# Edge-row products of two neighbouring tiles share the four column groups, and ScalarE makes the key one-hots of both halves of the table

## The chip, the cores and the metric

The kernel runs on one core of a Trainium2 chip. The metric is the device time of one execution in microseconds, taken as the median of several. A measurement of a kernel like this one repeats to a few tenths of a per cent: the three runs of the kernel before lie between 1228.31 and 1229.84 us, with a median of 1228.55.

## The reference

A small graph network on 3125 nodes with 16 features each and 103,125 directed edges with 13 features each, the edges sorted by target node. First come two graph convolutions with a residual and a layer norm. Then comes an edge-conditioned network with two rounds of messages and a GRU cell, again with residual and layer norm:

```
w = relu(edge_attr @ fnet_w1 + fnet_b1) @ fnet_w2 + fnet_b2     # one 16 x 16 matrix per edge
for _ in range(2):
    m   = einsum('ei,eio->eo', hx[src], w.reshape(-1, 16, 16))  # a message per edge
    agg = segment_sum(m, dst) / max(deg, 1)                     # summed by target node
    hx  = gru_cell(agg, hx)
```

The 16 x 16 matrix of an edge is never formed. With the 32 hidden values h of an edge, the message is the sum over k and i of h[k] x[i] W2[k, i, :]. So the kernel first sums the outer products of h and x over the edges of one target node, a table of 32 x 16 numbers per node, and multiplies that sum by W2 once.

## The kernel before, in words

The program has five stages: a stage that counts degrees and builds an adjacency matrix from edge tiles, two graph convolutions, and two GRU stages (first gathers at 309 and 767 us). Only the GRU stages are touched. If the edges are not sorted as expected the kernel takes another, slow path (the functions named `general`), which these inputs don't take.

A tile is 128 edges, a chunk is 14 tiles (`CH`), a GRU stage is 58 chunks (`CHUNKS`). The edges of a tile have target nodes within a window of 6 (`WIN`) consecutive nodes, so a chunk has 14 x 6 = 84 slots (`SLOTS`). In each chunk:

- The source rows x of the 128 edges of a tile come in one of two ways. For 6 tiles of an even chunk and 5 of an odd one (`POOL_T`) GpSimd gathers them from a table in DRAM, one indirect DMA a tile (L431), into a ring of four chunks; it asks for chunk c only when the sums of chunk c - 4 are done. For the 8 or 9 other tiles TensorE looks them up (`pick`, L1026): a one-hot of the low part of the source index (128 rows, two halves of the table, `key_hot`) is multiplied by the table in three bf16 parts, and VectorE selects among 13 results with a second one-hot (L731) and adds up (L736). The one-hots are made from a broadcast row of keys (`key_row`, loaded by SP into a ring of four): the half for keys 0 to 127 by VectorE with one comparison (`make_key_hot`, L704), the half for keys 128 to 255 by ScalarE with two activations, |key - n| and relu(1 - that) (`make_high_hot`, L500 and L504). Both are made two chunks ahead.
- VectorE widens the rows (`widen`, L757): each row times the edge's window one-hot, 6 x 16 = 96 columns a tile, the window having been put into PSUM by ScalarE (`copy_window`, L470 and L474).
- TensorE forms the edge-row products (`window_sums`, L1043). The stationary operand is the 128 x 32 hidden rows of a tile; the array is split into four groups of 32 columns, and group q takes four of the 16 features, that is 24 of the 96 columns. A tile so makes four products, one in each group, and a chunk 56. Each f32 product is two matmul instructions in the trace. Behind them come plain sums of the source rows (L1048).
- ScalarE copies the sums out (`copy_sums`, L480). TensorE multiplies them by W2 (`slot_sums`, L1058: four products of 84 columns, one in each group; L1063: the bias), ScalarE copies (`copy_msg`, L486), TensorE turns the result so that slots lie on partitions and adds the four groups (`turn_slots`, L1072), ScalarE copies (`copy_slots`, L492), TensorE places the 84 slots onto 64 nodes with a one-hot from VectorE (`place_slots`, L1079; `make_place`, L748), and VectorE adds them to the accumulator (`add_placed`, L697).

The order on each engine is written out by hand in a function `step` for chunk c; instructions of an engine run in that order and wait on semaphores. ScalarE's step is: one-hot of chunk c + 2 (both activations), slot copy of c - 2, sums copy of c, message copy of c - 1, window of c + 1. TensorE's is: placing of c - 3, lookups of c + 1, turn of c - 2, products and plain sums of c, slot products of c - 1. VectorE's is: key one-hot of c + 2, adding of c - 3, widening of c, place one-hot of c - 1, in the first stage two small one-hots of c + 1 (L709, L715), selecting of c + 1. The key one-hots of a stage's first two chunks are made ahead of its loop in the first stage, and at the end of the first stage for the second.

## Time and profile before

| | us |
|---|---|
| runs | 1229.84, 1228.31, 1228.55; median 1228.55 |
| profiled execution | 1227.3 |
| its span, first to last instruction | 1225.5 |
| TensorE, VectorE, ScalarE, GpSimd busy in the span | 1063.2, 1053.2, 577.8, 610.2 |
| granted TensorE clock, mean of the span | 0.95 of full |

Busy time is a union over instructions, and TensorE's matmuls are pipelined, so that their recorded durations overlap. The time from the start of one group of instructions to the start of the next tells more of them than the mean duration. "Idle before" is the time in which an engine stood still ahead of an instruction, with what released it; "issue" means that nothing in the trace held it. PEld is the weight load of TensorE, and runs beside its matmuls.

### The profile page before, as it was taken

How to read it: one execution, taken by the hardware profiler on the slowest of the kernel's cores; microseconds unless marked ns; L12 is line 12 of the kernel's file. 1: busy time of each engine (PE TensorE's matmuls, PEld its weight loads, DVE VectorE, ACT ScalarE, POOL GpSimd, SP SyncE). 2: the span in 40 equal slices, each digit the busy share in tenths (PEclk: the TensorE clock that was granted, in tenths of full speed). 3: DMA queues.
4: the chain of work that ended last, by engine and by line, in shares of the span. 5: the costliest groups of instructions: out<-in, count | busy, mean ns of one | idle time of the engine just before them, and what ended most of it. 6: DMA issues, size and time to landing. Idle time of an engine off the chain costs nothing.

```text
span 1225.5 us, 63603 instructions
## 1 busy us (share of the span) xinstructions
PE 1063.2 (87%) x25186; PEld 954.6 (78%) x25187; DVE 1053.2 (86%) x1782; ACT 577.8 (47%) x1110; POOL 610.2 (50%) x642
## 2 busy tenths in 40 slices
PE   1888888766799999999999995899999999999984
PEld 1655655566688899999899885798999899989973
DVE  8899999753799999999999993888989999999973
ACT  0677767600444554455454442344455455445531
POOL 0000000000677777777777730777777777777720
PEclk9999899977799999999999995899999999999995
DMA  2222222210333332233233320333233223323300
GB/s 69 72 90 90 90 90 90 86 51 16 106 77 77 80 82 73 73 85 78 73 81 81 73 57 14 85 76 76 73 80 83 73 76 85 73 73 84 79 14 7
DMA packets 74222, 88.53 MB, mean 72 GB/s; under 512 B 17639, under 2 KB 58656, under 8 KB 74144
## 3 DMA queue, kind: packets, MB, share of 16 engines
q1 hardware_dynamic: 53728, 82.15, 21.9%
q0 software_dynamic: 20416, 5.27, 4.9%
q8 instruction: 58, 0.95, 0.3%
q14 instruction: 20, 0.16, 0.0%
HBM read 72.75 MB, written 14.60 MB: 71 GB/s over the span
## 4 chain that ended last, share of the span: by engine, by line
PE 65%; DVE 3%; issue 3%; ACT 0%; DVEq 0%; ACTq 0%
PE psum L1026 41%; PE psum L1043 13%; PE psum L1058 4%; PE psum L1048 2%; PE psum L1167 2%; PE psum L1079 1%; PE psum L1063 1%; PE psum L1072 1%; DVE arena L731 1%; DVE arena L736 1%; DVE arena L757 1%; PE psum L952 0%; DVEq L690 0%; DVE arena L916 0%; PE psum L959 0%
## 5 line engine op out<-in xcount | busy, mean ns | idle before, releaser
L431 POOL DMA_INDIRECT arena<-table_dram,gidx x638 | 610.0, 956 | 563.3 <-DMA table_dram<-rings 356.6
L1026 PE MATMUL psum<-rings,arena 128*128 128x208 bf16 (+1 forms) x5916 | 531.2, 250 | 8.8 <-DVE arena L704 5.1
L1026 PEld LDWEIGHTS psum<-rings,arena 128*128 128x128 bf16 x5916 | 504.5, 98 | 24.6 <-issue 16.4
L731 DVE TENSOR_TENSOR arena<-psum,arena 128x416 f32<-128x416 f32 x522 | 265.6, 560 | 30.0 <-PE psum L1026 23.4
L736 DVE TENSOR_REDUCE arena<-arena 128x128 f32<-128x1664 f32 x116 | 231.4, 1995 | 4.0
L757 DVE TENSOR_TENSOR arena<-arena,psum 128x1344 f32<-128x1344 f32 x116 | 180.2, 1554 | 23.7 <-ACT psum L474 17.2
L1043 PE MATMUL psum<-arena 128*32 128x24 f32 x12992 | 174.2, 193 | 16.2 <-DVE arena L757 4.9
L458 ACT ACTIVATE arena<-psum 128x416 f32 x272 | 146.8, 540 | 61.7 <-ACT arena L458 39.0
L1043 PEld LDWEIGHTS psum<-arena 128*32 128x32 f32 x12992 | 145.2, 109 | 36.9 <-issue 25.2
L480 ACT ACTIVATE arena<-psum 128x420 f32<-128x420 f32 x116 | 60.4, 520 | 232.8 <-PE psum L1048 232.8
L504 ACT ACTIVATE arena<-arena,ones 128x1024 bf16<-128x1024 f16 x116 | 139.4, 1202 | 18.4 <-PE psum L1026 5.7
L500 ACT ACTIVATE arena<-arena,keys 128x1024 f16<-128x1024 f16 x116 | 138.1, 1190 | 8.7 <-issue 8.6
L1001 PE MATMUL psum<-rings 128*128 128x156 bf16 x816 | 111.0, 249 | 4.9 <-DVE carry L676 4.9
L492 ACT ACTIVATE arena<-psum 84x16 f32<-84x16 f32 x116 | 20.8, 179 | 169.1 <-PE psum L1072 169.1
L1001 PEld LDWEIGHTS psum<-rings 128*128 128x128 bf16 x816 | 78.0, 100 | 16.7 <-DVE carry L676 5.0
L995 PE MATMUL psum<-carry,rings 128*128 128x26 bf16 x271 | 54.2, 200 | 35.7 <-ACT arena L458 24.5
L995 PEld LDWEIGHTS psum<-carry,rings 128*128 128x128 bf16 x271 | 27.0, 100 | 64.7 <-ACT arena L458 59.6
L669 DVE TENSOR_TENSOR rings<-iota_l,key_ln 128x1800 bf16<-128x1800 bf16 x68 | 74.1, 1090 | 0.0
L667 DVE TENSOR_TENSOR rings<-iota_h,src_h 128x1536 bf16<-128x1536 bf16 x68 | 65.1, 958 | 8.8 <-PE psum L995 7.2
L1058 PE MATMUL psum<-arena,w2q 128*32 128x84 f32 x928 | 62.0, 323 | 3.0 <-issue 2.1
L972 PE MATMUL psum<-w_blocks,edges_sb 79*128 79x192 f32 x272 | 64.1, 360 | 0.1
L704 DVE TENSOR_SCALAR arena<-arena,keys 128x1024 bf16<-128x1024 f16 x116 | 58.7, 507 | 0.1
(152 smaller groups left out, 841.8 us busy)
## 6 DMA issues: line engine op xcount, KB each, us to landing
arena<-hidden_dram SPq DMA_DIRECT2D x116, 224.0 KB
arena<-keys_dram SPq DMA_DIRECT2D x58, 288.0 KB
arena<-keys_dram SPq DMA_DIRECT2D x58, 256.0 KB
hidden_dram<-fresh SPq DMA_DIRECT2D x68, 192.0 KB, 1.9
arena<-table_dram,gidx POOLq DMA_INDIRECT x638
edges_sb<-in_edge_t SPq DMA_DIRECT2D x68, 78.0 KB
table_dram<-rings SPq DMA_DIRECT2D x4, 200.0 KB, 1.9
fresh<-in_dst SPq DMA_DIRECT2D x1, 408.0 KB
```

Source lines behind the costliest of these rows:

```text
L431: pool.indirect_dma_start(out=xsrc[c % 4][:, j, :], out_offset=None, in_=rows[ph], in_offset=bass.IndirectOffsetOnAxis(ap=gidx[:, t:t + 1] ...
L458: nc.scalar.activation(adj[:, :, ds(first[u], W)], adj_sum[u], ACT.Copy).then_inc(adj_kept, 1)
L500: nc.scalar.activation(key_far[s][:, 0:w], key_row[r][:, 0:w], ACT.Abs, bias=keys[:, 1:2], scale=-1.0).then_inc(key_far_made, 1)
L504: nc.scalar.activation(key_hot[s][:, EC:EC + w], key_far[s][:, 0:w], ACT.Relu, bias=ones[:, 0:1], scale=-1.0).then_inc(high_hot_ready, 1)
L731: nc.vector.tensor_tensor(picked[:, j:j + m, :, :], pick_bank[j // 2][:, 0:m * LOWS * FEAT].rearrange("p (j b f) -> p j f b", j=m, f=FEAT) ...
L736: nc.vector.tensor_reduce(xsrc[r][:, POOL_T[s]:CH, :], picked[:, 0:mine, :, :], AX.X, ALU.add).then_inc(xsrc_ready, 1)
L757: nc.vector.tensor_tensor(xwin[s].rearrange("p (j n i) -> p j n i", n=WIN, i=FEAT), xsrc[r].rearrange("p j (o i) -> p j o i", o=1).to_broa ...
L995: last = mm(adj_sum[u][:, :, 0:1], behind, carry[s][:, u, :], start=True, stop=False, skip_group_check=True)
L1001: last = mm(to, hot_h[s][:, tile // 2, :, tile % 2], hot_l[s][:, tile // 2, :, tile % 2].rearrange("p (l n) -> p l n", n=WIN), start=(firs ...
L1026: last = mm(pick_bank[j // 2][:, at:at + (t1 - t0) * FEAT], key_hot[s][:, a * EC + j * P:a * EC + (j + 1) * P], parts[:, k, t0:t1, :], sta ...
L1043: mm(sum_bank[q * 32:(q + 1) * 32, j * QW:(j + 1) * QW], hidden_ring[r][:, j * HIDDEN:(j + 1) * HIDDEN], win[:, :, q * 4:(q + 1) * 4], sta ...
L1058: mm(slot_bank[r * 32:(r + 1) * 32, 0:SLOTS], w2q[:, r, :], part[:, r, :], start=True, stop=(r > 0), tile_position=(0, 32 * r), skip_group ...
```

## The change

- Edge-row products: an even tile uses column groups 0 and 1, the odd tile behind it groups 2 and 3. Each product takes 8 of the 16 features, 48 columns. A tile makes two products, a chunk 28. The sums take as many PSUM columns as before (7 pairs x 48 = 14 x 24 = 336).
- Slot products: as a partition block now belongs to the even or the odd tile of a pair, W2 is laid out for both (`w2_pair`). There are eight products of 42 columns (`HALF`), two rounds over the four groups; the second round accumulates onto the first. The bias has two products of 42 columns as before. The result has 42 columns with both tiles of a pair on different rows.
- The turn becomes two products, one for the even and one for the odd tiles, into partitions 0 to 63 and 64 to 127, in column groups of 64. Slots then lie on 128 partitions, 44 of them padding; the place one-hot, the copies and the slot constants are widened accordingly, and the padding columns of the message buffers are set to zero once.
- Key one-hots: VectorE's comparison is gone. ScalarE makes the near half (L500 and L504 with the other key column) and the far half, four activations a chunk. In its step the first three (near |.|, near relu, far |.|) stand where the two stood, and the far relu stands behind the slot copy and ahead of the sums copy. TensorE waits for one semaphore in place of two, and SP for one in place of two ahead of loading a key row.

The core of the diff (sizes of constants and host-side layouts are left out):

```diff
@@ sizes @@
+HALF = SLOTS // 2
-QW = WIN * 4
-TW = CH * QW
+QW = WIN * FEAT // 2
+TW = CH // 2 * QW
@@ -353,7 +354,6 @@
 
             def load_keys(g, c, r):
                 if later(c, 4):
-                    sp.wait_ge(key_hot_ready, c + (g * CHUNKS - 3))
                     sp.wait_ge(key_far_made, c + (g * CHUNKS - 3))
                     sp.sem_inc(load_turn, 1)
                 w = (CH - POOL_T[r % 2]) * P
@@ -483,26 +482,31 @@
-                nc.scalar.activation(msg_sb[s], slot_bank[:, 0:SLOTS], ACT.Copy).then_inc(msg_copied, 1)
+                nc.scalar.activation(msg_sb[s][:, 0:HALF], slot_bank[:, 0:HALF], ACT.Copy).then_inc(msg_copied, 1)
...
-                nc.scalar.activation(slots_sb[s], place_bank[0:SLOTS, 0:FEAT], ACT.Copy).then_inc(slots_copied, 1)
...
-            def make_high_hot(g, c, s, r, n):
...
+                nc.scalar.activation(slots_sb[s], place_bank[:, 0:FEAT], ACT.Copy).then_inc(slots_copied, 1)
...
+            def make_near_hot(g, c, s, r, n):
                 w = (CH - POOL_T[s]) * P
                 act.wait_ge(key_row_in[r], (n + g * SLOT_USES[r]) * 16)
-                if later(c, 2):
-                    act.wait_ge(high_hot_ready, c + (g * CHUNKS - 1))
-                nc.scalar.activation(key_far[s][:, 0:w], key_row[r][:, 0:w], ACT.Abs, bias=keys[:, 1:2], scale=-1.0).then_inc(key_far_made, 1)
-                act.wait_ge(key_far_made, c + (1 + g * CHUNKS))
+                if g > 0 or later(c, 1):
+                    act.wait_ge(key_hot_ready, c + g * CHUNKS)
+                nc.scalar.activation(key_far[0][:, 0:w], key_row[r][:, 0:w], ACT.Abs, bias=keys[:, 0:1], scale=-1.0).then_inc(key_near_made, 1)
+                act.wait_ge(key_near_made, c + (1 + g * CHUNKS))
                 if later(c, 2):
                     act.wait_ge(pick_done, pairs_until(g, c) - PAIRS)
-                nc.scalar.activation(key_hot[s][:, EC:EC + w], key_far[s][:, 0:w], ACT.Relu,
-                                     bias=ones[:, 0:1], scale=-1.0).then_inc(high_hot_ready, 1)
+                nc.scalar.activation(key_hot[s][:, 0:w], key_far[0][:, 0:w], ACT.Relu, bias=ones[:, 0:1], scale=-1.0)
+                nc.scalar.activation(key_far[1][:, 0:w], key_row[r][:, 0:w], ACT.Abs, bias=keys[:, 1:2], scale=-1.0).then_inc(key_far_made, 1)
+            def make_far_hot(g, c, s):
+                w = (CH - POOL_T[s]) * P
+                act.wait_ge(key_far_made, c + (1 + g * CHUNKS))
+                nc.scalar.activation(key_hot[s][:, EC:EC + w], key_far[1][:, 0:w], ACT.Relu, bias=ones[:, 0:1], scale=-1.0).then_inc(key_hot_ready, 1)
@@ -519,15 +523,18 @@
                         if g == 0:
-                            make_high_hot(0, 0, 0, 0, 1)
-                            make_high_hot(0, 1, 1, 1, 1)
+                            for c in range(2):
+                                make_near_hot(0, c, c, c, 1)
+                                make_far_hot(0, c, c)
                         copy_window(g, 0, 0)
 
                         def step(c, s, r, n):
                             if within(c, 2):
-                                make_high_hot(g, c + 2, s, (r + 2) % 4, n + (r + 2) // 4)
+                                make_near_hot(g, c + 2, s, (r + 2) % 4, n + (r + 2) // 4)
                             if later(c, 2):
                                 copy_slots(g, c - 2, s)
+                            if within(c, 2):
+                                make_far_hot(g, c + 2, s)
                             copy_sums(g, c, s)
@@ -695,13 +703,6 @@
-            def make_key_hot(g, c, s, r, n):
-                dve.wait_ge(key_row_in[r], (n + g * SLOT_USES[r]) * 16)
-                if later(c, 2):
-                    dve.wait_ge(pick_done, pairs_until(g, c) - PAIRS)
-                w = (CH - POOL_T[s]) * P
-                nc.vector.tensor_scalar(key_hot[s][:, 0:w], key_row[r][:, 0:w], keys[:, 0:1], None, ALU.is_equal).then_inc(key_hot_ready, 1)
 
@@ -808,6 +809,9 @@
                     nc.vector.memset(sum_bank[:, TW:TW + SLOTS], 0.0)
+                    if ph == GRU1:
+                        for s in range(2):
+                            nc.vector.memset(msg_sb[s][:, HALF:P // 2], 0.0)
@@ -840,8 +844,6 @@
                         link_fast(last)
                     else:
                         def step(c, s, r, n):
-                            if within(c, 2):
-                                make_key_hot(g, c + 2, s, (r + 2) % 4, n + (r + 2) // 4)
                             if later(c, 3):
                                 add_placed(g, c - 3, 1 - s, window_first(c - 3))
                             widen(g, c, s, r, n)
@@ -1016,7 +1013,6 @@
 
             def pick(g, c, s):
                 pe.wait_ge(key_hot_ready, c + (1 + g * CHUNKS))
-                pe.wait_ge(high_hot_ready, c + (1 + g * CHUNKS))
                 for j in range(CH - POOL_T[s]):
                     if j % 2 == 0 and later(c, 1):
                         pe.wait_ge(picked_low, pairs_until(g, c) + (j // 2 + 1 - PAIRS))
@@ -1039,9 +1035,10 @@
                 for j in range(CH):
                     win = xwin[s][:, j * WIN * FEAT:(j + 1) * WIN * FEAT].rearrange("p (n i) -> p n i", i=FEAT)
-                    for q in range(4):
-                        mm(sum_bank[q * 32:(q + 1) * 32, j * QW:(j + 1) * QW],
-                           hidden_ring[r][:, j * HIDDEN:(j + 1) * HIDDEN], win[:, :, q * 4:(q + 1) * 4],
+                    for half in range(2):
+                        q = j % 2 * 2 + half
+                        mm(sum_bank[q * 32:(q + 1) * 32, j // 2 * QW:(j // 2 + 1) * QW],
+                           hidden_ring[r][:, j * HIDDEN:(j + 1) * HIDDEN], win[:, :, half * 8:(half + 1) * 8],
                            start=True, stop=True, tile_position=(0, 32 * q))
@@ -1053,14 +1050,14 @@
-                part = sums_sb[s][:, 0:TW].rearrange("p (m r) -> p r m", r=4)
-                for r in range(4):
-                    mm(slot_bank[r * 32:(r + 1) * 32, 0:SLOTS], w2q[:, r, :], part[:, r, :], start=True, stop=(r > 0),
-                       tile_position=(0, 32 * r), skip_group_check=True)
-                to = slot_bank[0:32, 0:SLOTS].rearrange("p (j e n) -> p e j n", e=2, n=WIN)
+                part = sums_sb[s][:, 0:TW].rearrange("p (m r) -> p r m", r=FEAT // 2)
+                for r in range(FEAT // 2):
+                    q = r % 4
+                    mm(slot_bank[q * 32:(q + 1) * 32, 0:HALF], w2q[:, r, :], part[:, r, :], start=(r < 4), stop=(r > 4),
+                       tile_position=(0, 32 * q), skip_group_check=True)
                 plain = sums_sb[s][:, TW:TW + SLOTS].rearrange("p (j e n) -> p e j n", e=2, n=WIN)
                 for e in range(2):
-                    last = mm(to[:, e, :, :], b2_rows[:, e, :], plain[:, e, :, :], start=False, stop=True,
+                    last = mm(slot_bank[0:32, 0:HALF], b2_rows[:, e, :], plain[:, e, :, :], start=False, stop=(e == 1),
                               tile_position=(0, 0), skip_group_check=True)
                 last.then_inc(slotted, 1)
@@ -1069,7 +1066,10 @@
-                mm(place_bank[0:SLOTS, 0:FEAT], msg_sb[s], fold[:, :], start=True, stop=True).then_inc(slot_turned, 1)
+                for e in range(2):
+                    last = mm(place_bank[e * 64:(e + 1) * 64, 0:FEAT], msg_sb[s], fold[:, e * FEAT:(e + 1) * FEAT],
+                              start=True, stop=True, tile_position=(0, 64 * e))
+                last.then_inc(slot_turned, 1)
```

## Rows read from the trace of the kernel before

**Rows 1.** The page, part 1: busy microseconds, share of the span, instructions of each engine.

```profile
PE 1063.2 (87%) x25186; PEld 954.6 (78%) x25187; DVE 1053.2 (86%) x1782; ACT 577.8 (47%) x1110; POOL 610.2 (50%) x642
```

**Rows 2.** Busy us by stretch: stretch, length, PE, PEld, DVE, ACT, POOL, clock, DMA share, GB/s.

```profile
360.00:720.00 360.00, 348.80 (x9792) 325.67 (x9780) 343.24 (x578) 180.12 (x354) 268.22 (x279) 1.00 0.32 78
800.00:1180.00 380.00, 366.17 (x10186) 343.33 (x10187) 345.02 (x503) 191.41 (x371) 278.33 (x294) 1.00 0.30 76
...
775.00:1000.00 225.00, 213.71 (x5836) 199.99 (x5835) 203.62 (x294) 108.77 (x208) 170.29 (x180) 0.99 0.30 75
```

**Rows 3.** The chain of waits from 360 to 720 us, shares by line.

```profile
by line: PE psum L1026 62.8%; PE psum L1043 19.7%; PE psum L1058 5.3%; PE psum L1048 3.9%; issue 3.2%; PE psum L1079 2.2%; PE psum L1063 1.6%; PE psum L1072 1.3%
```

**Rows 4.** Line 757 in each stage: duration min/median/max, first and last start.

```profile
L757 DVE TENSOR_TENSOR arena<-arena,psum x58: 1536/1555/1558, 328.8 to 734.5; 128x1344 f32<-128x1344 f32 x58
...
L757 DVE TENSOR_TENSOR arena<-arena,psum x58: 1535/1555/1557, 780.4 to 1189.2; 128x1344 f32<-128x1344 f32 x58
```

**Rows 5.** Line 431, the gathers, in each stage; same columns.

```profile
L431 POOL DMA_INDIRECT arena<-table_dram,gidx x319: 938/944/1234, 309.3 to 718.7; - x160
...
L431 POOL DMA_INDIRECT arena<-table_dram,gidx x319: 938/944/2101, 767.4 to 1172.8; - x160
```

**Rows 6.** TensorE's timeline in one chunk: start, time, line, shape, count.

```profile
603.26 0.25 PE L1072 MATMUL psum<-fold,arena 128*84 128x16 f32 x2
603.44 1.45 PE L1043 MATMUL psum<-arena 128*32 128x24 f32 x110
...
605.21 0.49 PE L1058 MATMUL psum<-arena,w2q 128*32 128x84 f32 x8
605.49 0.33 PE L1063 MATMUL psum<-arena,b_rows 128*32 128x42 f32 x4
605.66 0.28 PE L1079 MATMUL psum<-arena 84*16 84x64 f32 x2
```

**Rows 7.** The same in a chunk without a stall.

```profile
723.81 1.12 PE L1043 MATMUL psum<-arena 128*32 128x24 f32 x110
724.75 0.18 PE L1048 MATMUL psum<-arena 128*32 128x12 f32 x1
```

**Rows 8.** Weight loads in the chunk of group 6; idle time before them in brackets.

```profile
603.44 0.69 PEld L1043 LDWEIGHTS psum<-arena 128*32 128x32 f32 x69
604.32 0.48 PEld L1043 LDWEIGHTS psum<-arena 128*32 128x32 f32 x42 [0.19 <-issue]
```

**Rows 9.** VectorE's groups, 360 to 720 us: busy, mean ns of one, idle before.

```profile
L704 DVE TENSOR_SCALAR arena<-arena,keys 128x1152 bf16<-128x1152 f16 x25 | 12.9, 516 | 0.0
L704 DVE TENSOR_SCALAR arena<-arena,keys 128x1024 bf16<-128x1024 f16 x25 | 12.3, 494 | 0.0
```

**Rows 10.** ScalarE's groups in the same stretch.

```profile
L504 ACT ACTIVATE arena<-arena,ones 128x1152 bf16<-128x1152 f16 x25 | 31.4, 1256 | 2.9
L500 ACT ACTIVATE arena<-arena,keys 128x1152 f16<-128x1152 f16 x25 | 31.0, 1240 | 0.0
L504 ACT ACTIVATE arena<-arena,ones 128x1024 bf16<-128x1024 f16 x25 | 28.7, 1149 | 3.0
L500 ACT ACTIVATE arena<-arena,keys 128x1024 f16<-128x1024 f16 x25 | 28.5, 1141 | 5.6 <-issue 5.6
L480 ACT ACTIVATE arena<-psum 128x420 f32<-128x420 f32 x51 | 26.5, 520 | 98.9 <-PE psum L1048 98.9
...
L492 ACT ACTIVATE arena<-psum 84x16 f32<-84x16 f32 x51 | 9.1, 179 | 66.5 <-PE psum L1072 66.5
```

**Rows 11.** ScalarE's timeline behind the first GRU stage.

```profile
750.18 1.28 ACT L553 ACT_TABLE_LOAD   x1
760.02 0.90 ACT L553 ACTIVATE arena<-arena 128x800 f32<-128x800 f32 x1 [8.56 <-DVE arena L920]
```

**Rows 12.** TensorE's timeline at the first lookup.

```profile
319.17 6.06 PE L1026 MATMUL psum<-rings,arena 128*128 128x208 bf16 x41 [5.08 <-DVE arena L704]
```

**Rows 13.** The page, part 6: a table store; KB, us from issue to landing.

```profile
table_dram<-rings SPq DMA_DIRECT2D x4, 200.0 KB, 1.9
```

More of the change, by code:

```diff
@@ L86, in gnn_kernel @@
         sums_sb = [carve(TW + SLOTS) for s in range(2)]
-        msg_sb = [carve(SLOTS) for s in range(2)]
-        slots_sb = [carve(FEAT, SLOTS) for s in range(2)]
-        place = [carve(SPAN, SLOTS) for s in range(2)]
+        msg_sb = [carve(P // 2) for s in range(2)]
+        slots_sb = [carve(FEAT) for s in range(2)]
+        place = [carve(SPAN) for s in range(2)]
         x1 = carve(NT * FEAT).rearrange("p (t f) -> p t f", f=FEAT)
@@ L540, in _ @@
                         if g == 0:
-                            make_high_hot(1, 0, 0, 0, 1)
-                            make_high_hot(1, 1, 1, 1, 1)
+                            for c in range(2):
+                                make_near_hot(1, c, c, c, 1)
+                                make_far_hot(1, c, c)
                 with act.Else():
```

51 lines of the change are left out of this document (24 added, 27 removed).

## Prediction

> **What bounds the kernel now.** I read the page's engine shares first: TensorE is busy 87% of the span, VectorE 86%, ScalarE 47%, GpSimd 50% [rows 1]. Two engines near full say nothing of which one sets the end, so next come the two GRU stages, the only place that the change touches. In the middle of each, TensorE and VectorE are busy for 96 and 93% of 740 us, and GpSimd for 74% [rows 2]. The chain of waits through the first stage decides: 360 us of it lie on TensorE to the last percent, 62.8% in the key lookups of line 1026, 19.7% in the edge-row products of line 1043 [rows 3].
>
> A chunk's length comes from the widening (line 757), which runs once per chunk: the first stage has 58 from 328.8 to 734.5, so (734.5 - 328.8) / 57 = 7.12 us a chunk; the second (1189.2 - 780.4) / 57 = 7.17 [rows 4]. TensorE's 7.12 us are by those shares [rows 3]: lookups 4.47, products 1.40, slot products (L1058) 0.38, plain sums (L1048) 0.28, stalls ("issue") 0.23, placing (L1079) 0.16, bias (L1063) 0.11, turn (L1072) 0.09.
>
> GpSimd is the hidden second. It makes 319 gathers a stage whatever the other engines do, and where it isn't held back it makes 180 in 225 us, 1.25 us each [rows 2]: 319 x 1.25 = 399 us. It took from 309.3 to 718.7 and from 767.4 to 1172.8 [rows 5], 409 and 405 us. It is ahead of the others by the four-deep ring of gathered rows, no more.
>
> **Window products (gain).** A chunk has 56 products of 24 columns, each two instructions: 112. They become 28 products of 48 columns: 56 instructions, same columns in all. In a chunk without stall the 112 take 724.75 - 723.81 = 0.94 us [rows 7], 8.4 ns each; the other 0.46 of the mean 1.40 is stalling: after 69 weight loads the queue is idle for 0.19 us with nothing to wait for [rows 8]. Bounds for the new 56. If only the count matters, 56 x 8.4 = 0.47. If columns matter, each group streams 7 products x 2 x 48 = 672 columns. The bias product gives the quick rate: four instructions of 42 columns in one group from 605.49 to 605.66, 1.0 ns a column, so 0.67 us. The slot product gives the slow one: two of 84 columns per group from 605.21 to 605.49, 1.67 ns a column, so 1.12 us [rows 6]. The bias product reads runs of six neighbouring elements, the slot product single elements four apart; the new window product reads runs of eight, so I take the row with runs, 0.67. The stall goes with it, as 56 loads end before the 69th. Gain 0.73 (ends 0.93 and 0.28).
>
> The trace gives the two rates but not their reason. The Trainium skill ("SBUF — State Buffer", section "Door 1: The DMA port swizzle") says that SBUF is read in 16-byte lines and that each access which crosses to another line is penalised. By that rule single elements 16 bytes apart pay and runs of eight don't, which again gives 0.67; the measured 1.67 against 1.0 ns agrees, but no row shows four groups reading runs of more than four.
>
> **Slot products, bias, turn (cost).** Four products of 84 columns over four groups become eight of 42 in two rounds: 168 columns per group as before, at the slow rate 0.28 by the timeline [rows 6], 0.38 in the chain. Their elements now lie eight apart, not four. I keep 0.38; ends 0.17 (quick rate) and 0.76 (twice the step, twice the cost). The bias stays at four instructions of 42 columns: nothing. The turn gets a second product: 0.09 more by its share in the chain. It also stands in a new 64-column grouping between 128-wide lookups and 32-wide products. The present turn with its change to the 32-wide grouping takes 603.44 - 603.26 = 0.18 us [rows 6], so one more change costs between 0 and 0.18; with the product I take +0.18 (ends 0.09 and 0.27).
>
> A rule speaks against this edit: the Trainium skill ("TensorEngine Tiling (Array Packing)", section "Key Properties") says that changing the tiling mode, not just the tile, drains TensorE. By it the upper end, +0.27, is the price, and the sum below would be 0.09 a chunk more on TensorE, still under GpSimd's pace; the 0.18 us ahead of the products is the only row that bears on it.
>
> TensorE after: 7.12 - 0.73 + 0.18 = 6.57 a chunk, 6.62 in the second stage.
>
> **VectorE's one-hot goes.** 25 of 516 and 25 of 494 ns in 50 chunks [rows 9], 0.50 a chunk. VectorE is busy 343.24 us in 360 / 7.12 = 50.6 chunks, 6.79 each, and 345.02 / 53.0 = 6.51 in the second stage [rows 2]; it falls to 6.3 and 6.0, under TensorE. The two memsets of padding run once. Without this edit TensorE's gain would have stopped at 6.79.
>
> **ScalarE takes two more instructions** of the kind of lines 500 and 504: (1256 + 1240 + 1149 + 1141) / 2 = 2390 ns a chunk [rows 10]. It is busy 180.12 / 50.6 = 3.56, so 5.95 of 6.6. Each of the two goes where it now waits: the near half (1.2) before the slot copy, which waits 66.5 / 51 = 1.30 for the turn; the far half's second instruction (1.2) between slot copy and sums copy, which waits 98.9 / 51 = 1.94 for the plain sums [rows 10]. The second wait also shrinks by the 0.73 that the products save: 1.94 - 1.20 - 0.73 = 0.01. So ScalarE just arrives in time, and I cost it nothing; queued behind it are the sums copy and the window that the widening waits for. Were it late, that time would be VectorE's and at last TensorE's. SP loses a wait: key rows are asked for chunks ahead, nothing.
>
> At the ends: the first lookup now waits 5.08 us, released by VectorE's one-hot [rows 12]; it will wait for ScalarE's four instructions, at most 1.2 later. The second stage's first one-hots, four more of 1.2, run behind the first stage: the table load starts at 750.18 and the sigmoid at 760.02 [rows 11], a cover of 8.6 us for 4.8. Nothing.
>
> **The sum.** TensorE alone would bring the last widening from 734.5 to 328.8 + 1.2 + 57 x 6.57 = 704.5, and from 1189.2 to 780.4 + 57 x 6.62 = 1157.7. What is late next is the gather. First stage: 309.3 + 399 = 708 at the unhindered pace, 719 at the present one; I take 712, as some gathers in this stage run long beside small VectorE work that stays. Landing costs about 1.9 us by the table store [rows 13], so 714: 20.5 us gained. Second stage: 767.4 + 399 + 1.9 = 1168: 21 us. What follows the last chunk stays. The profiled execution took 1227.3 us (span 1225.5), so 1227.3 - 41.5 = 1185.8; the runs' median lies 1.25 above it, 1187; one more for a first chunk that starts later: **1188 us**, 3.3% less. GpSimd as the bound makes this firm: TensorE may cost 0.2 more than 6.57 and little changes.
>
> **Rivals.**
> A. The products stream at the slow rate, since four groups read at once (for: the only row with four groups and many columns; against: the present products move 96 columns in 4 x 8.4 ns, 0.35 ns each, where the slow rate gives 0.42). TensorE then takes 6.57 + 0.45 = 7.02, 0.10 a chunk saved: 114 x 0.10 = 11 us, 1217.
> B. Slower: strided reading decides, and its cost grows with the step. Products 1.12, slot products 0.76, turn +0.27: 7.12 - 0.28 + 0.38 + 0.27 = 7.49, 114 x 0.37 = 42 us more, 1271. It turns to loss where the slot products and the turn cost more than the products save; with the slot products alone at 0.76 and the products at 0.67 it doesn't. For: the 1.67 ns; against: the lookups' share doesn't move, and the step of 4 has only one row.
> C. The change does not do what it is for: ScalarE's waits cannot be filled, as the sums copy stands behind an instruction of 1.2 us and the widening behind the copy. 5.95 busy and about 1.2 of wait left is 7.15: no change, 1227 to 1231. Against: the two waits are each as long as what is put there.
> D. GpSimd's pace itself improves without VectorE's 16-bit one-hot: below 1181. For: gathers of up to 1234 ns against a median of 944 [rows 5]; against: that kind needs the first stage only.
>
> **How the numbers follow.** Forecast (1181 to 1200) 0.66, A with what lies between (1200 to 1222) 0.17, C 0.04, B 0.08, D 0.05. A measurement of this kernel tells 0.2% (2.5 us) from no change. Faster: 0.66 + 0.17 + 0.05 = 0.88; same 0.04 from C; slower 0.08 from B. The range reaches over the forecast and to A's value and leaves B, C and D out, 0.17, with a little of A: 1181 to 1218.
>
> **What would show it.** L1043 has 56 instructions a chunk and its first-to-next distance is near 0.7 us without a stall; L1058 has 16 and keeps 0.28 to 0.38; the first and last widening lie 6.7 us a chunk apart; GpSimd's waits for the plain sums vanish and the widening or the products wait for gathers; ScalarE is busy near 85% in the stages, with hardly any wait before the sums copy. A last gather still at 718 and 1172, or a widening that waits for ScalarE, would make it wrong.

## The result and the profile after

The changed kernel takes 1185.53 us (median of four runs, 1181.81 to 1186.13) beside 1228.43 of the kernel before (four runs in the same comparison): a ratio of 0.9667, 95% interval 0.9636 to 0.9698, 3.3% less. Forecast were 1188 us. The profiled execution of after is the fastest of its four (1181.81 us, span 1180.0); its rows are read against before's span of 1225.5.

Line numbers of after lie one to nine below those of before: gathers L430, copies L479 (sums) and L491 (slots), widening L758, lookups L1022, products L1040, plain sums L1045, slot products L1056, bias L1060, turn L1070, placing L1079. First the page, part 1, engine shares, to set against [rows 1]:

```profile
PE 999.3 (85%) x19850; PEld 894.5 (76%) x19851; DVE 995.2 (84%) x1668; ACT 827.8 (70%) x1342; POOL 603.7 (51%) x642
```

TensorE has 5336 instructions fewer: 116 chunks x 46, and that is 56 products less, 8 slot products and 2 turns more. VectorE is 58 us lighter (116 x 0.50), ScalarE 250 us heavier. Of the span, TensorE and VectorE are still at 85 and 84%, two points less each; which engine sets the end is not to be seen here. The chain of waits says it, by line, first for 360 to 690 us, then for 780 to 1130:

```profile
by line: POOL arena L430 41.5%; PE psum L1022 23.8%; issue 18.8%; PE psum L1040 4.1%; DMA arena<-table_dram,gidx 2.4%; PE psum L1056 1.8%; PE psum L1070 1.2%; ACT arena L499 1.1%; ACT arena L509 1.1%; ACT arena L504 1.1%; PE psum L1045 1.0%
...
by line: POOL arena L430 50.4%; issue 20.8%; PE psum L1022 10.2%; DMA arena<-table_dram,gidx 8.1%; PE psum L1040 3.8%; DVE arena L758 3.6%; PE psum L1056 0.9%; PE psum L1045 0.8%; PE psum L1070 0.5%; PE psum L1079 0.3%; PE psum L1060 0.3%; 
```

Before, GpSimd did not appear in this row at all [rows 3]; now its gathers and "issue", most of which is the 0.30 us between one gather and the next, are 60 to 71%. The widening and the gathers of the two stages, for [rows 4, 5]; under each row what the widening waited for:

```profile
L758 DVE TENSOR_TENSOR arena<-arena,psum x58: 1554/1555/1556, 329.4 to 711.3; 128x1344 f32<-128x1344 f32 x58
...
  DMA arena<-table_dram,gidx: 11.7, 9
...
L758 DVE TENSOR_TENSOR arena<-arena,psum x58: 1544/1555/1556, 755.5 to 1144.4; 128x1344 f32<-128x1344 f32 x58
...
  DMA arena<-table_dram,gidx: 45.6, 30
...
L430 POOL DMA_INDIRECT arena<-table_dram,gidx x319: 940/944/1127, 308.8 to 706.8; - x160
...
L430 POOL DMA_INDIRECT arena<-table_dram,gidx x319: 940/944/1306, 742.2 to 1139.7; - x160
```

A chunk takes 381.9 / 57 = 6.70 and 388.9 / 57 = 6.82 us (7.12 and 7.17). The gathers take 398.0 and 397.4 us, 1.25 each from end to end: nothing holds them back. Nine widenings of the first stage wait for them and thirty of the second. The first stage starts with a lead: the gathers of its first chunk end 13 us ahead of the first widening. No widening waits for a gather before chunk 30; up to there a chunk takes 6.50 us, TensorE's pace, and behind it 6.93.

Where the 45.5 us of span went: 22.7 from first gather to last widening of the first stage (425.2, 402.5), 19.6 in the second (421.8, 402.2), 2.0 between the last widening and the next stage's first gather (32.9, 30.9), 0.5 ahead and 0.7 behind.

TensorE's timeline in two chunks of after, for [rows 6]:

```profile
404.84 0.29 PE L1070 MATMUL psum<-fold,arena 128*64 128x16 f32 x4
405.07 0.82 PE L1040 MATMUL psum<-arena 128*32 128x48 f32 x56
405.70 0.46 PE L1045 MATMUL psum<-arena 128*32 128x12 f32 x13
...
411.43 0.29 PE L1070 MATMUL psum<-fold,arena 128*64 128x16 f32 x4
411.65 0.87 PE L1040 MATMUL psum<-arena 128*32 128x48 f32 x55
...
412.47 0.50 PE L1056 MATMUL psum<-arena,w2q 128*32 128x42 f32 x16
412.77 0.33 PE L1060 MATMUL psum<-arena,b_rows 128*32 128x42 f32 x4
```

From product to plain sum 405.70 - 405.07 = 0.63 us, no stall inside (over the 116 chunks 0.64 in the median, 0.66 in the mean, before 1.41 and 1.39); from turn to product 0.23 and 0.22; from slot product to bias 0.30.

### The profile page after: what moved, and what is told of

The parts are those of the page before. It is cut to its first block, busy times and chain, and to the rows that moved or that the text cites. A ratio compares the mean times of both kernels' runs of the same rounds, so it can differ in the third digit from the quotient of the medians.

```text
span 1180.0 us, 52876 instructions
## 1 busy us (share of the span) xinstructions
PE 999.3 (85%) x19850; PEld 894.5 (76%) x19851; DVE 995.2 (84%) x1668; ACT 827.8 (70%) x1342; POOL 603.7 (51%) x642
## 4 chain that ended last, share of the span: by engine, by line
POOL 27%; PE 23%; issue 12%; DVE 5%; DMA 3%; ACT 1%; DVEq 0%; POOLq 0%; ACTq 0%
POOL arena L430 27%; PE psum L1022 14%; DMA arena<-table_dram,gidx 3%; PE psum L1040 3%; DVE arena L758 2%; PE psum L1167 2%; PE psum L1056 1%; DVE arena L732 1%; DVE arena L737 1%; PE psum L1070 1%; PE psum L1045 1%; PE psum L1079 0%; PE psum L1060 0%; PE psum L949 0%; ACT arena L499 0%
## 5 line engine op out<-in xcount | busy, mean ns | idle before, releaser
L430 POOL DMA_INDIRECT arena<-table_dram,gidx x638 | 603.5, 946 | 536.7 <-DMA table_dram<-rings 342.9
L1022 PE MATMUL psum<-rings,arena 128*128 128x208 bf16 (+1 forms) x5916 | 532.9, 251 | 11.1 <-ACT arena L509 7.5
L1022 PEld LDWEIGHTS psum<-rings,arena 128*128 128x128 bf16 x5916 | 505.6, 98 | 25.6 <-issue 12.0
L732 DVE TENSOR_TENSOR arena<-psum,arena 128x416 f32<-128x416 f32 x522 | 258.5, 559 | 8.1 <-PE psum L1022 7.5
L758 DVE TENSOR_TENSOR arena<-arena,psum 128x1344 f32<-128x1344 f32 x116 | 180.3, 1555 | 61.7 <-DMA arena<-table_dram,gidx 57.2
L503 ACT ACTIVATE arena<-arena,ones 128x1024 bf16<-128x1024 f16 x116 | 139.5, 1202 | 15.0 <-PE psum L1022 2.7
L499 ACT ACTIVATE arena<-arena,keys 128x1024 f16<-128x1024 f16 x116 | 138.1, 1190 | 5.6 <-issue 5.3
L509 ACT ACTIVATE arena<-arena,ones 128x1024 bf16<-128x1024 f16 x116 | 138.9, 1197 | 0.3
L504 ACT ACTIVATE arena<-arena,keys 128x1024 f16<-128x1024 f16 x116 | 137.6, 1186 | 0.0
L1040 PE MATMUL psum<-arena 128*32 128x48 f32 x6496 | 100.4, 209 | 36.8 <-DVE arena L758 34.9
L1040 PEld LDWEIGHTS psum<-arena 128*32 128x32 f32 x6496 | 85.2, 109 | 44.2 <-issue 41.7
L479 ACT ACTIVATE arena<-psum 128x420 f32<-128x420 f32 x116 | 60.0, 517 | 38.9 <-PE psum L1045 37.2
L491 ACT ACTIVATE arena<-psum 128x16 f32<-128x16 f32 x116 | 20.9, 180 | 75.8 <-PE psum L1070 75.6
L1056 PE MATMUL psum<-arena,w2q 128*32 128x42 f32 x1856 | 65.2, 255 | 0.2
```

The costliest lines, as they stand in the source:

```text
L430: pool.indirect_dma_start(out=xsrc[c % 4][:, j, :], out_offset=None, in_=rows[ph], in_offset=bass.IndirectOffsetOnAxis(ap=gidx[:, t:t + 1] ...
L499: nc.scalar.activation(key_far[0][:, 0:w], key_row[r][:, 0:w], ACT.Abs, bias=keys[:, 0:1], scale=-1.0).then_inc(key_near_made, 1)
L503: nc.scalar.activation(key_hot[s][:, 0:w], key_far[0][:, 0:w], ACT.Relu, bias=ones[:, 0:1], scale=-1.0)
L504: nc.scalar.activation(key_far[1][:, 0:w], key_row[r][:, 0:w], ACT.Abs, bias=keys[:, 1:2], scale=-1.0).then_inc(key_far_made, 1)
L509: nc.scalar.activation(key_hot[s][:, EC:EC + w], key_far[1][:, 0:w], ACT.Relu, bias=ones[:, 0:1], scale=-1.0).then_inc(key_hot_ready, 1)
L732: nc.vector.tensor_tensor(picked[:, j:j + m, :, :], pick_bank[j // 2][:, 0:m * LOWS * FEAT].rearrange("p (j b f) -> p j f b", j=m, f=FEAT) ...
```

## The experiments

Theory after the result: three limits lie close together, TensorE first, the gathers next, VectorE with its one-hot third; the products lower the first, moving the one-hot lowers the third, and what remains is the second. Rivals: one of the two edits did it all; or TensorE is still the bound.

**The products alone.** The changed kernel, with VectorE making the near half as before:

```
-                nc.scalar.activation(key_far[0]..., ACT.Abs, ...)
-                nc.scalar.activation(key_hot[s][:, 0:w], key_far[0][:, 0:w], ACT.Relu, ...)
+                nc.vector.tensor_scalar(key_hot[s][:, 0:w], key_row[r][:, 0:w], keys[:, 0:1], None, ALU.is_equal)
```

> The changed kernel with VectorE making the near half of the key one-hots again (ScalarE makes the far half alone, as before). Theory (TensorE set the pace before, gathers set it after, both edits are needed in the first stage only): TensorE near 6.5 us a chunk, VectorE again 6.8 busy in the first stage, so its last widening lies near 720 instead of 711 us, and the second stage, where VectorE has 0.3 us less to do, stays with the gathers: 1190 to 1202 us. Rival 1, the products alone made the gain: 1183 to 1187. Rival 2, the one-hot alone made it: 1222 to 1230. If the long gathers of the first stage came from VectorE's 16-bit one-hot, they are back: first to last gather more than 400 us with more than 20 intervals above 1.3 us.

It took 1196.6 us, ratio 0.9734 (0.9708 to 0.9761). Its chain of waits from 360 to 690 us:

```profile
by line: issue 25.6%; DVE arena L738 20.6%; DVE arena L733 17.6%; PE psum L1031 7.7%; DVE arena L759 4.2%; DVEq L733 3.7%; DMA arena<-table_dram,gidx 3.5%; DVE arena L750 2.8%; DVE arena L711 2.1%; DVE arena L706 1.7%; DVEq L731 1.3%; DVE a
```

The widening and the gathers of its first stage:

```profile
L759 DVE TENSOR_TENSOR arena<-arena,psum x58: 1534/1535/1556, 329.1 to 722.9; 128x1344 f32<-128x1344 f32 x58
...
L432 POOL DMA_INDIRECT arena<-table_dram,gidx x319: 940/944/1801, 310.4 to 716.2; - x160
```

And its busy times in that stretch, columns as in [rows 2]:

```profile
360.00:690.00 330.00, 309.62 (x7049) 288.58 (x7046) 322.52 (x551) 175.25 (x333) 251.07 (x260) 0.99 0.34 81
```

VectorE is busy 322.52 of 330 us and leads the chain: 393.8 / 57 = 6.91 us a chunk. The one-hot that stays on it costs 11 us once the products are cheap. The gathers were lengthened with it: those of the first stage take 405.8 us, and 38 of the 319 lasted over 0.97 us (10 in the changed kernel). The second stage, which was expected to stay with the gathers, lost too, 6.89 us a chunk against 6.82.

**The one-hot alone.** The kernel before, with ScalarE making both halves:

```
-                nc.vector.tensor_scalar(key_hot[s][:, 0:w], key_row[r][:, 0:w], keys[:, 0:1], None, ALU.is_equal)
+                nc.scalar.activation(key_far[0]..., ACT.Abs, ...)
+                nc.scalar.activation(key_hot[s][:, 0:w], key_far[0][:, 0:w], ACT.Relu, ...)
```

> The kernel before with the key one-hots of both halves made by ScalarE, products as before. Theory: TensorE's chunk stays 7.1 us, so nothing moves, 1222 to 1232 us, and VectorE idles 0.4 us more a chunk. Rival 2 (VectorE was the bound): 1185 to 1200. Rival 3 (ScalarE late without the shorter products, as the far half stands ahead of the sums copy): above 1235.

It took 1231.95 us, ratio 1.003 (1.0011 to 1.0048): a loss of 0.3%. The widening of its two stages and its wait for ScalarE's window copy:

```profile
L756 DVE TENSOR_TENSOR arena<-arena,psum x58: 1554/1556/1557, 328.5 to 737.1; 128x1344 f32<-128x1344 f32 x58
...
  ACT psum L472: 24.3, 40
...
L756 DVE TENSOR_TENSOR arena<-arena,psum x58: 1554/1555/1560, 782.8 to 1190.4; 128x1344 f32<-128x1344 f32 x58
...
  ACT psum L472: 25.7, 48
```

7.17 and 7.15 us a chunk, as before within 0.05. VectorE now waits 50 us for ScalarE, but has that time, since it waits for TensorE's lookups anyway. So the edit is worth nothing alone and 11 us beside the other.

**One gather less per chunk.** From the fifth chunk on the last gathered tile of a chunk isn't fetched; its rows stay those of an earlier chunk, so the output differs. TensorE and VectorE do the same work as in the changed kernel.

```
-                            for j in range(POOL_T[c % 2]):
+                            for j in range(POOL_T[c % 2] if c < 4 else POOL_T[c % 2] - 1):
```

> The changed kernel without one gather in each chunk from the fifth on (that tile keeps the rows of an earlier chunk, so its messages are other ones; all other work stays). Theory: gathers set the pace of the changed kernel at 5.5 x 1.25 = 6.88 us a chunk; at 4.5 x 1.25 = 5.63 TensorE with its own 6.4 to 6.6 sets it: 1155 to 1170 us. Rival (TensorE or ScalarE already runs at the same pace): 1182 to 1187.

It took 1146.62 us, ratio 0.933 (0.9303 to 0.9358), 39 us less than the changed kernel and 8 less than the theory's lower end. The widening in each stage, and the chain of the whole run by line:

```profile
L758 DVE TENSOR_TENSOR arena<-arena,psum x58: 1554/1555/1557, 329.7 to 698.0; 128x1344 f32<-128x1344 f32 x58
...
L758 DVE TENSOR_TENSOR arena<-arena,psum x58: 1542/1555/1557, 742.1 to 1109.6; 128x1344 f32<-128x1344 f32 x58
...
PE psum L1022 42%; PE psum L1040 7%; PE psum L1056 4%; PE psum L1070 2%; PE psum L1167 2%; PE psum L1079 1%; PE psum L1045 1%; PE psum L1060 1%; DVE arena L732 1%; DVE arena L737 1%; DVE arena L758 1%; PE psum L949 0%; ACT arena L509 0%; AC
```

No gather stands in the chain any more, and a chunk takes 6.46 and 6.45 us: that is TensorE's own pace after the change, and the gathers are what keeps the changed kernel from it. The rival (TensorE is still the bound) falls.

**Slot products in runs.** ScalarE's copy of the sums writes them in another order, so that a slot product reads 42 neighbouring elements instead of elements eight apart:

```
-                nc.scalar.activation(sums_sb[s], sum_bank[:, 0:TW + SLOTS], ACT.Copy)
+                nc.scalar.activation(sums_sb[s][:, 0:TW].rearrange("p (r m) -> p m r", r=FEAT // 2),
+                                     sum_bank[:, 0:TW].rearrange("p (m r) -> p m r", r=FEAT // 2), ACT.Copy)
+                nc.scalar.activation(sums_sb[s][:, TW:TW + SLOTS], sum_bank[:, TW:TW + SLOTS], ACT.Copy)
```

> The changed kernel with the sums copied out in another order, so that the eight slot products read 42 neighbouring elements instead of elements 32 bytes apart; ScalarE's copy is split into two instructions. If the reading of single elements is what made the slot products slow, the time from the first slot product to the first bias product falls from 0.30 to about 0.17 us; if four groups reading at once made it, 0.30 stays. The whole time stays within 4 us, unless the reordered copy costs ScalarE more than 0.5 us.

One run, 1186.51 us: no change. TensorE's timeline, first slot product to first bias:

```profile
409.31 0.34 PE L1058 MATMUL psum<-arena,w2q 128*32 128x42 f32 x14
409.46 0.20 PE L1062 MATMUL psum<-arena,b_rows 128*32 128x42 f32 x1
```

0.15 us where the changed kernel takes 0.30 for the same sixteen instructions: the time of these products hangs on how far apart their elements lie, not on four column groups running at once. Not every chunk shows it: 49 of the 116 take under 0.2 us (in the changed kernel none takes under 0.29), but in most of the others a stall of about 0.2 us falls inside the step, so that its mean goes from 0.32 to 0.26 only. The pace did not move, as TensorE is not the bound. The reordered copy costs ScalarE 0.52 us a chunk (0.76 + 0.28, before 0.52).

**Why does VectorE's one-hot cost 11 us?** Its 0.5 us may simply be too much for VectorE; or it may hold up the gathers, whose longest in the first stage lasted 1801 ns with it and 1127 without. Three kernels, the changed one each, add one instruction per chunk to VectorE, on spare data, that nobody waits for. First the compare that the change had removed:

```
+                            nc.vector.tensor_scalar(wide[:, 1000:1576].bitcast(bf16), wide[:, 0:576].bitcast(f16), keys[:, 0:1], None, ALU.is_equal)
```

> The changed kernel plus one instruction of VectorE a chunk that nobody waits for: the compare of 1152 columns from 16-bit numbers into 16-bit numbers that VectorE made before the change, with spare input and output. Theory, that this kind of instruction holds up the gathers' own instructions on GpSimd: the mean gather between 360 and 690 us is 946 ns here before the addition, 964 and 971 in the two kernels in which VectorE makes that half, and goes back to 960 to 972; the longest goes from 1055 to over 1150 ns; the gathers of the first stage take 404 to 407 us (398.0) and those of the second 399 to 401 (397.4), and the time rises by 5 to 9 us to 1190 to 1195. Rival, that the longer gathers came from VectorE making something that others wait for: the mean gather stays within 4 ns of 946, the time within 3 us of 1185.5.

Then a sum of two operands:

```
+                            nc.vector.tensor_tensor(wide[:, 1000:1360], wide[:, 0:360], wide[:, 400:760], ALU.add)
```

> The changed kernel plus one instruction of VectorE a chunk that nobody waits for: a sum of two spare f32 operands of 360 columns, of about the same 0.5 us as the 16-bit compare of the run beside it. Theory, that it is the kind of instruction that holds up the gathers and not VectorE's busy time: the mean gather between 360 and 690 us stays within 4 ns of 946, the longest under 1100 ns, the first stage's gathers at 397 to 400 us, the time within 3 us of 1185.5. Rival, that 0.5 us more of any work on VectorE makes the widening late and so the gathers: time and gathers as with the 16-bit compare, 1190 to 1195.

They took 1196.94 and 1196.32 us, ratios 0.9745 (0.9711 to 0.9780) and 0.9737 (0.9701 to 0.9773). The gathers of the first stage with the compare (count, busy us, mean ns, idle before):

```profile
L430 POOL DMA_INDIRECT arena<-table_dram,gidx x319 | 310.5, 973 | 407.3 <-DMA table_dram<-rings 310.4 <-issue 88.4 <-PE psum L1046 8.5
```

and with the sum:

```profile
L430 POOL DMA_INDIRECT arena<-table_dram,gidx x319 | 311.4, 976 | 406.5 <-DMA table_dram<-rings 309.6 <-issue 88.1 <-PE psum L1046 8.8
```

The changed kernel has 947 ns there. The compare did to the gathers what was expected (406.5 us from first to last in the first stage, 400.5 in the second), at a time 2 us above its range. The sum lengthens the gathers as the compare does: my theory that only the 16-bit compare does so falls, and the two runs don't part VectorE's time from the gathers. So a third was made, with a reduction of one operand:

```
+                            nc.vector.tensor_reduce(wide[:, 1000:1030], wide[:, 0:420].rearrange("p (a b) -> p a b", b=14), AX.X, ALU.add)
```

> The changed kernel plus one instruction of VectorE a chunk that nobody waits for: a reduction of 420 spare f32 numbers, one operand in SBUF, about 0.5 us. In the two kernels with an extra compare or an extra sum, gathers that ran beside the extra instruction took 1.10 to 1.32 us, and the mean rose to 973 and 976 ns in the first stage; beside the long reduction and the selects already there they take 0.94. Theory, that only some kinds of instruction hold the gathers up, and that VectorE's own time is what costs the 11 us: the mean gather of the first stage stays at 944 to 952 ns, and yet the first stage runs at 6.85 to 6.95 us a chunk, since VectorE has 0.5 more to do in its 6.37, and the time is 1191 to 1198. Rival, that the longer gathers cost the 11 us: the time stays within 3 us of 1185.5. Second rival, that any instruction holds them up: the mean gather is at 970 or above again.

It took 1191.38 us, ratio 0.9733 (0.9691 to 0.9775; the kernel before ran at 1223.26 beside it). Its gathers in the first stage:

```profile
L430 POOL DMA_INDIRECT arena<-table_dram,gidx x319 | 307.8, 965 | 406.6 <-DMA table_dram<-rings 309.6 <-issue 89.0 <-PE psum L1046 7.9
```

Of the 131 gathers that ran beside the reduction for 0.05 us or more, in both stages, none lasted over 0.97 us, while 40 of 120 did beside the compare and 24 of 123 beside the sum. It matters which of the two starts first. Of gathers that started inside the added instruction, with more than 0.15 us of it left, 22 of 28 lasted over 0.97 us with the compare, 24 of 26 with the sum and none of 37 with the reduction; of those that were running when it started, 18 of 87, none of 89 and none of 88. One moment with the sum, GpSimd's timeline and VectorE's:

```profile
410.20 1.12 POOL L430 DMA_INDIRECT arena<-table_dram,gidx  x1 [0.30 <-issue]
...
409.98 0.52 DVE L847 TENSOR_TENSOR arena<-arena 128x360 f32<-128x360 f32 x1
```

and one with the reduction:

```profile
451.35 0.95 POOL L430 DMA_INDIRECT arena<-table_dram,gidx  x1 [0.30 <-issue]
...
451.06 0.58 DVE L847 TENSOR_REDUCE arena<-arena 128x30 f32<-128x420 f32 x1
```

The gather of 410.20 starts inside the sum, which has 0.30 us left, and lasts 0.18 longer than the usual 0.94; the other starts inside the reduction, which has 0.29 left, and lasts 0.95. The Trainium skill ("SBUF — State Buffer", section "SBUF: two separate sides") says that VectorE and GpSimd share one pair of ports, which a VectorE instruction in a two-port mode takes whole, and also one with two SBUF inputs, this against a GpSimd instruction that reads SBUF. The traces agree for the sum (two inputs in SBUF; a gather takes its row numbers, `gidx`, from there), for the reduction (one) and for the compare, if its 0.44 ns a column (508 ns for 1152) is such a mode; that the port is the cause no run shows by itself.

The mean of 965 with the reduction, over the 944 to 952 expected, comes from 14 gathers of the first stage beside the small one-hots of L710, L716 and L749 that were there already: VectorE's longer chunk shifts them onto gathers. So the expectation of an unchanged mean was wrong, and the claim on the instruction right.

And the price: VectorE's busy time from 360 to 690 us with the reduction (columns as in [rows 2]):

```profile
360.00:690.00 330.00, 309.86 (x7086) 289.71 (x7085) 328.27 (x555) 279.25 (x435) 250.41 (x262) 1.00 0.35 82
```

VectorE is full (328.27 of 330), and the first stage runs at 6.87 us a chunk, with the compare and the sum at 6.90 and 6.91. VectorE's own time is thus enough for the loss, with no gather held up by the added instruction; the reduction does last somewhat longer than the other two (0.58 us against 0.53 and 0.52 in the mean). By the medians its kernel is 5 us faster than theirs, but the kernel before was 4 us faster beside it, too (1223.26, beside the other two 1227.42). The ratios, 0.9733 against 0.9745 and 0.9737, don't tell the three apart, nor from the products alone (0.9734). What the held-up gathers add to VectorE's time is not shown.

**Nearer to the balance.** If the gathers are the bound at 6.82 and TensorE could do 6.46, one lookup in four chunks can go back to TensorE:

```
-POOL_T = (6, 5)
+POOL_T = (6, 5, 5, 5)
```

(and the index by chunk modulo four where it was modulo two).

> The changed kernel with the source-row lookups split anew: 6, 5, 5, 5 tiles of four neighbouring chunks come by gather (21 in four chunks, 22 before), so TensorE looks up one tile more in four chunks. Theory, that the gathers are the changed kernel's bound with TensorE close behind: gathers need 5.25 x 1.25 = 6.56 us a chunk, TensorE its own 6.45 (the pace measured with one gather less) plus a quarter of a tile's lookup of about 0.53, 6.58; both stages run at 6.60 to 6.65 a chunk where the changed kernel has 6.70 and 6.82. That takes 3 to 6 us from the first stage and 10 to 12 from the second: 1168 to 1173 us beside 1185.5. Rival, that TensorE sets the changed kernel's pace and the gathers merely keep up: the added lookup costs 0.13 us x 116 = 15 us, 1200. Second rival, that VectorE is next (a quarter of a select and of a reduction more, about 0.2 us a chunk on a VectorE busy 87% in the second stage): no gain, 1183 to 1188.

It took 1163.26 us (1161.66 to 1165.82), ratio 0.9468 (0.9434 to 0.9503): 22 us less than the changed kernel, 5 below what was expected. Its chain from 360 to 690 us, and its widening:

```profile
by line: PE psum L1022 64.5%; PE psum L1040 10.8%; PE psum L1056 5.7%; issue 4.6%; PE psum L1070 3.1%; PE psum L1045 2.1%; PE psum L1079 2.0%; PE psum L1060 1.8%; ACT arena L499 1.5%; ACT arena L504 1.5%; ACT arena L509 1.5%; ACT arena L469
...
L758 DVE TENSOR_TENSOR arena<-arena,psum x58: 1554/1555/1557, 330.8 to 710.4; 128x1344 f32<-128x1344 f32 x58
...
L758 DVE TENSOR_TENSOR arena<-arena,psum x58: 1543/1555/1558, 754.6 to 1128.4; 128x1344 f32<-128x1344 f32 x58
```

6.66 and 6.56 us a chunk. TensorE sets the pace, no widening waits for a gather. The gathers are close behind in the second stage: 305 of them, from first to last 380.0 us, are 6.56 us a chunk as well. Now the slot products in runs should pay, and both were put together:

> The split 6, 5, 5, 5 and ScalarE's reordered copy of the sums together. The reordered copy alone left the changed kernel where it was (the slot products fell from 0.30 to 0.15 us a chunk, but the gathers held the pace); with the new split TensorE is on the chain of waits in both stages (65% of it the lookups), at 6.66 and 6.56 us a chunk. Theory, that a chunk is worth what the slower of TensorE and VectorE needs: in the first stage VectorE is busy 325.2 of 330 us, 6.57 a chunk, and gives TensorE's 0.15 room for at most 0.09; in the second it needs 6.18 and TensorE comes down to 6.41. That is 2 to 5 us and 8 to 9 us, together 10 to 13: 1150 to 1154 us beside the 1163.3 of the split alone. Rival, that the 0.52 us more on ScalarE (5.85 busy of 6.66 in the split, so 6.37) now makes the sums copy late: no gain or a loss, 1160 to 1170.

1159.81 us (1158.47 to 1159.93), ratio 0.9469 (0.9429 to 0.9509): 3.5 us less than the split alone by the medians, where 10 to 13 were expected, and the two ratios don't tell them apart. The widening:

```profile
L760 DVE TENSOR_TENSOR arena<-arena,psum x58: 1554/1556/1556, 329.5 to 705.7; 128x1344 f32<-128x1344 f32 x58
...
L760 DVE TENSOR_TENSOR arena<-arena,psum x58: 1546/1555/1557, 749.5 to 1122.5; 128x1344 f32<-128x1344 f32 x58
...
  ACT psum L473: 8.7, 30
```

The first stage gained 0.06 a chunk (6.60) of at most 0.09, the second only 0.02 (6.54) of 0.15. Three things stood against it there. TensorE itself saved less than 0.15, since stalls fall inside the step: from first slot product to first bias 0.22 us in the mean of all chunks, against 0.33 in the split alone. The widening waits thirty times for ScalarE's window copy, five times as long as in the split alone (8.7 and 1.8 us): part of the rival came true. And the theory had left out the gathers, though the expectation of the split had them at 6.56 us a chunk. Those of the second stage:

```profile
L430 POOL DMA_INDIRECT arena<-table_dram,gidx x305: 940/944/2205, 736.6 to 1117.5; - x153
```

Nothing holds them back (no wait is longer than the usual 0.3 us), and they take 380.9 us; the last widening starts 4 us behind the last of them. From first gather to last widening the second stage takes 385.9 us, in the split alone 387.1: with these gathers hardly more was to be had there.

## Why the prediction was right, and where its steps missed

The mechanism held: TensorE's gain passes the gathers, and these become the bound. The steps, one by one:

- **Products.** Forecast 0.67 us for 56 instructions without a stall, measured 0.63 where there is none. At 672 columns a group that is 0.94 ns a column, the quick rate with four groups at once; rivals A and B are refuted, and the reordered copy shows why the slot products had the slow one. The stall has left the products, as forecast, but not the kernel: in 33 places in the plain sums and slot products TensorE still needs 0.13 to 0.7 us from one instruction to the next, 6 us in all (before 253 places with 62 us, most of them in the products).
- **Slot products.** Kept at 0.28 to 0.38, measured 0.30 by the timeline: a step of eight costs what a step of four did.
- **Turn.** Forecast +0.18 a chunk (0.09 to 0.27), measured +0.14. From turn to products it grew from 0.18 to 0.23; the larger part stands ahead of the turn. The last lookup before the turns of [rows 6] and of the first chunk above, and the turns' weight loads:

```profile
603.18 0.25 PE L1026 MATMUL psum<-rings,arena 128*128 128x192 bf16 x1
...
404.67 0.25 PE L1022 MATMUL psum<-rings,arena 128*128 128x192 bf16 x1
...
603.18 0.24 PEld L1072 LDWEIGHTS psum<-fold,arena 128*84 128x84 f32 x2
...
404.84 0.20 PEld L1070 LDWEIGHTS psum<-fold,arena 128*64 128x64 f32 x4 [0.16 <-issue]
```

  From the last lookup to the first product 603.44 - 603.18 = 0.26 us before and 405.07 - 404.67 = 0.40 after (the medians over the chunks are 0.27 before and 0.40 with a gather less, where the products seldom wait). After the change the turn's weight load stands idle for 0.16 us, and nothing in the trace holds it. The second product and the new grouping came together, and no run parts their prices. The rule on the drain that I had weighed (the Trainium skill, "TensorEngine Tiling (Array Packing)", section "Key Properties") would put a stop at a change of grouping. The trace agrees with a stop at that place, at about half of the +0.27.
- **TensorE's pace.** Forecast 6.57, measured 6.46 in the first stage with a gather less. There the products took 0.70 off and the turn put 0.14 back, near the forecast. The missed term is the stretch from the first plain sum to the first slot product, which the forecast left alone: in the mean it fell from 0.41 to 0.18 us, as stalls had lain there too. Lookups, slot products and waits put 0.13 back.
- **VectorE.** Forecast 6.3 a chunk in the first stage; 313.99 us busy in 330 at 6.70 a chunk make 6.37. That the products alone would stop at VectorE was right; at 6.91, not 6.79.
- **ScalarE.** Forecast 5.95 a chunk at no cost, measured 284.68 / 330 x 6.70 = 5.78. The waits of its copies after, in all (us, times, longest), to set against the 98.9 and 66.5 us of [rows 10] in 51 chunks:

```profile
ACT arena L491 <- PE psum L1070: 75.6, 65, 5.1
...
ACT arena L479 <- PE psum L1045: 37.2, 46, 4.3
```

  0.32 us a chunk before the sums copy and 0.65 before the slots copy, forecast 0.01 and 0.10: there was more room than worked out. The gathers' stretching of the chunk is part of it: with a gather less, 0.14 and 0.61 remain. With the one-hot alone, the cover showed its limit: 50 us of VectorE's waiting for ScalarE.
- **Gathers, first stage.** Two errors of opposite sign. Forecast 712 for the end of the gathers, since I kept a part of their lengthening; they ended at 707.7. Before, 41 of the 319 lasted over 0.97 us; after, 10. That is rival D's reason, at a fraction of the time. And the widening came 3.6 us behind the last gather, not 1.9. That 3.6 is no landing, as VectorE was busy up to this widening; the last one in the stage that waits for gathers is that of chunk 54. But the landing of a table store was the wrong row: where a widening waits for gathers, it starts 1.6 to 4.0 us behind the end of the chunk's last one, 2.8 in the median of 39. Two widenings of the second stage that wait for gathers, and the last gather of each one's chunk (GpSimd's timeline, then VectorE's):

```profile
844.98 0.94 POOL L430 DMA_INDIRECT arena<-table_dram,gidx  x1 [0.30 <-issue]
...
872.44 0.94 POOL L430 DMA_INDIRECT arena<-table_dram,gidx  x1 [0.30 <-issue]
...
848.28 1.55 DVE L758 TENSOR_TENSOR arena<-arena,psum 128x1344 f32<-128x1344 f32 x1 [1.77 <-DMA arena<-table_dram,gidx]
...
877.05 1.55 DVE L758 TENSOR_TENSOR arena<-arena,psum 128x1344 f32<-128x1344 f32 x1 [2.57 <-DMA arena<-table_dram,gidx]
```

  848.28 - 845.92 = 2.4 us and 877.05 - 873.38 = 3.7 us from the end of the instruction to the rows' use. The sum was 711.3 against 714, because the two errors cancel in part; that much of the agreement is luck.
- **Second stage.** Forecast 21 us, measured 19.6: the gathers took what was forecast (397.4 us from first to last), and the last widening came 3.8 us behind the last one, not 1.9.
- **Between the stages.** Cost at nothing, measured -2.0 us. It stays at 32.9 with the one-hot alone (737.1 to 770.0) and is 31.1 with the products alone (722.9 to 754.0), so it goes with the products; TensorE's shorter last chunks would explain it.

By its own sum the profiled execution should have taken 1186 us; it took 1181.8, and the median of the runs 1185.5.

## What to carry to other kernels

Before pricing a cut on the bound engine, work out the pace of each other engine and queue that repeats per step, in the same unit: here 7.12, 6.79 and 6.88 us a chunk lay close enough that 0.66 us off TensorE gave 0.42 in one stage and 0.35 in the other. An edit worth nothing alone can be worth 11 us beside another, when it moves the engine that is next; and once the bound has moved, work goes back the other way, from GpSimd to TensorE, for more than half of the first gain again. A bound that was passed once stays in the next sum: the last forecast here left out the gathers, and of its 10 to 13 us 3.5 came. A landing is read from a transfer of the same kind and queue.

## What the runs showed of the hardware

- An indirect gather of 128 rows holds GpSimd 0.94 us and repeats every 1.25; its rows could be used 1.6 to 4.0 us after the instruction's end (39 widenings that waited for them, median 2.8).
- VectorE's f32 sum with two SBUF inputs and its 16-bit compare lengthen a gather that starts while they run, by up to 0.37 us; its f32 reduction with one input doesn't (24 of 26, 22 of 28 and none of 37 lasted over 0.97 us).
- f32 products of 32 columns of weights stream at 0.94 ns a column in each of four groups at once; with elements eight or four apart 1.67 to 1.8, with runs 0.9.
- A turn of two products in a 64-wide grouping, between lookups over the whole array and products in 32-wide groups, takes 0.14 us more of TensorE than one product of 84 columns of weights in their place; its weight load stands idle for 0.16 us ahead of it.
